# GNN layer with residual layer norm: c2 added by VectorE in halves, scaling by ScalarE, first edge transposes behind the threshold search

**Profile.** The page is one execution under the profiler, slowest core; times in us unless marked ns, Lnnn a source line. Parts: engine busy times, 40 slices in busy tenths (PEclk is TensorE's granted clock), DMA queues, the critical chain, the costliest instruction groups (busy, mean ns, idle before and its releaser), DMA issues.

```text
span 1161.5 us, 27882 instructions
## 1 busy us (share of the span) xinstructions
PE 1097.6 (94%) x6730; PEld 839.7 (72%) x6730; DVE 1003.6 (86%) x3410; ACT 580.3 (50%) x1275; POOL 766.0 (66%) x795
## 2 busy tenths in 40 slices
PE   1779999999999999999999999999999999999982
PEld 1457777777777777777777777777777777777762
DVE  5548988989999989999999999998999999999884
ACT  0145555555555555555555555555555555555531
POOL 6777777777777776776776766766766767764000
PEclk9899999999999999999999999999999999999997
DMA  6259988988888888888888888888888888888661
GB/s 177 69 140 258 256 244 263 262 242 264 253 245 262 247 251 257 245 248 259 248 244 251 257 251 249 253 254 245 254 258 239 256 258 244 254 255 241 190 174 58
DMA packets 276445, 272.23 MB, mean 234 GB/s; under 512 B 35325, under 2 KB 201239, under 8 KB 276415
## 3 DMA queue, kind: packets, MB, share of 16 engines
q1 hardware_dynamic: 197469, 194.17, 58.0%
q0 software_dynamic: 25088, 51.43, 15.2%
q10 hardware_dynamic: 53858, 26.29, 8.1%
HBM read 194.28 MB, written 77.48 MB: 234 GB/s over the span
## 4 chain that ended last, share of the span: by engine, by line
PE 91%; DVE 4%; ACT 1%; DMA 1%; issue 1%; POOL 1%; SPq 0%; ACTq 0%; DVEq 0%; POOLq 0%
PE pZn L639 15%; PE pHn L626 14%; PE pHn L623 14%; PE pM L607 8%; PE pAU L616 7%; PE pXdH L601 7%; PE pXdH L603 7%; PE pXn L595 7%; PE pZn L637 4%; PE pXs L586 4%; PE pXdH L586 4%; DVE stats L995 1%; DMA xd<-in_x_dram,gi 1%; DVE on L1010 1%; DVE on L991 1%
## 5 line engine op out<-in xcount | busy, mean ns | idle before, releaser
L440 POOL DMA_INDIRECT xs<-in_x_dram,gi x392 | 387.4, 988 | 177.1 <-issue 113.9
L440 POOL DMA_INDIRECT xd<-in_x_dram,gi x392 | 374.1, 954 | 119.6 <-issue 115.6
L626 PEld LDWEIGHTS pHn<-lm,agw 128*128 128x128 f32 x1568 | 205.9, 192 | 93.7 <-issue 93.7
L1010 DVE TENSOR_SCALAR on<-on,mv,rstd 128x128 f32<-128x128 f32 x784 | 221.0, 363 | 7.1
L639 PEld LDWEIGHTS pZn<-u,hn 128*128 128x128 f32 x1568 | 206.0, 192 | 7.2
L707 ACT ACTIVATE h<-h,b1c 128x512 f32<-128x512 f32 x98 | 70.8, 722 | 278.3 <-DVE h L959 278.3
L626 PE MATMUL pHn<-lm,agw 128*128 128x128 f32 x1568 | 206.6, 275 | 0.0
L639 PE MATMUL pZn<-u,hn 128*128 128x128 f32 x1568 | 206.6, 275 | 0.0
L623 PE MATMUL pHn<-xnT,u1a 128*128 128x512 f32 x392 | 200.6, 594 | 0.0
L991 DVE TENSOR_TENSOR on<-pZn,xn 128x512 f32<-128x512 f32 x196 | 135.1, 689 | 52.6 <-PE pZn L639 41.9
L731 ACT ACTIVATE hn<-pHn,c1c 128x512 f32<-128x512 f32 x196 | 134.8, 688 | 87.0 <-PE pHn L626 83.7
(11 more groups left out here) (104 smaller groups left out, 1139.9 us busy)
## 6 DMA issues: line engine op xcount, KB each, us to landing
agw<-agu_d SPq DMA_DIRECT2D x784, 64.5 KB
xn<-in_x_dram SPq DMA_DIRECT2D x98, 512.0 KB
out_dram<-on SPq DMA_DIRECT2D x97, 512.0 KB
agu_d<-agu ACTq DMA_DIRECT2D x98, 258.0 KB
wb<-ws_d SPq DMA_DIRECT2D x98, 256.0 KB
mk<-mask_d SPq DMA_DIRECT2D x98, 128.0 KB
xs<-in_x_dram,gi POOLq DMA_INDIRECT x392
xd<-in_x_dram,gi POOLq DMA_INDIRECT x392
```

Source lines behind the costliest of these rows:

```text
L440: pool.indirect_dma_start(rows[:, u, j, :], None, x[:, :], bass.IndirectOffsetOnAxis(ap=gi[:, u, k, j:j + 1], axis=0)).then_inc(gathered[u ...
L626: last = nc.tensor.matmul(pHn[:, :].rearrange("p (g j q) -> p j g q", j=G, q=P // G)[:, j], agw[:, u, b * G + j, 0:D], lm[:, b * G + j, :] ...
L1010: last = nc.vector.tensor_scalar(z[:, g, :], z[:, g, :], mv[:, b, g, 0:1], rstd[:, b, g:g + 1], ALU.subtract, ALU.mult)
```

**Timings so far.**

| What | us |
|---|---|
| median of 3 runs (range) | 1162.82 (1160.92 to 1163.43) |
| profiled execution, its own time | 1163.21 |
| its span | 1161.5 |
| PE busy | 1097.6 (94%) |
| PEld busy | 839.7 (72%) |
| DVE busy | 1003.6 (86%) |
| ACT busy | 580.3 (50%) |
| POOL busy | 766.0 (66%) |

**Computes.**

```python
# x (100000, 128) f32; src, dst (50000,) with dst sorted; w (50000,)
def gnn(h, w, src, dst, W1, b1, W2, b2, U1, c1, U2, c2):
    msg_in = concatenate([h[src], h[dst], w[:, None]], axis=1)
    msg = relu(msg_in @ W1 + b1) @ W2 + b2
    agg = segment_max(msg, dst, num_segments=n)       # 0 where a node has no edge
    upd_in = concatenate([h, agg], axis=1)
    return relu(upd_in @ U1 + c1) @ U2 + c2
out = layernorm(x + gnn(x, ...), axis=-1)             # eps 1e-5, no scale or shift
```

**Modification.** The split of c2 into three bf16 parts, its way through memory, and the product of `ones` with them are removed. Instead c2 is loaded once into all partitions (`c2b`), DVE adds it to the node rows of the next step, writing `on`, in two halves at the end of an iteration (`shift_rows`), and the residual adds `pZn` to `on`. DVE's normalisation (subtract the mean, multiply by 1/std) becomes a tiny operation for the offset -mean/std (`scales`), and ACT applies scale and offset in four activations per half (`normalise`). On ACT the copy of gather indices moves from the start of an iteration to near its end. On PE the transposes of the first gathered rows move behind all `cut_tiles` of the threshold search. Declarations of tensors and semaphores are left out below.

```diff
@@ -63,11 +62,8 @@
         eps2 = sb("eps2", [P, 1])
         mask0 = sb("mask0", [1, 1], bf16)
         ident = sb("ident", [P, P])
-        row2 = sb("row2", [1, D])
-        part2 = sb("part2", [1, 3, D], bf16)
         w1w = sb("w1w", [P, 1])
-        c23 = sb("c23", [P, G * D], bf16)
-        ones = sb("ones", [P, P], bf16)
+        c2b = sb("c2b", [P, D])
 
         ints = sb("ints", [P, 3, CH, P], i32)
         wrow = sb("wrow", [P, CH, P])
@@ -284,12 +279,12 @@
             sp.wait_ge(padded, 1)
             load_edges(src, dst, edge_weight.bitcast(i32), dst_in, src_in, edge_weight_in)
 
-            sp.dma_start(row2[0:1, :], c2.rearrange("(a d) -> a d", a=1)).then_inc(rows_in, 16)
             for t, a in ((w1a, W1[0:D, :]), (w1b, W1[D:2 * D, :]), (w2, W2[:, :]), (u1b, U1[D:2 * D, :]),
                          (u1a, U1[0:D, :]), (u2, U2[:, :])):
                 sp.dma_start(t[:, :], a).then_inc(weights_in, 16)
             for t, a in ((b1c, b1), (b2c, b2), (c1c, c1)):
                 sp.dma_start(t[:, :], a.rearrange("(d a) -> d a", a=1)).then_inc(weights_in, 16)
+            sp.dma_start(c2b[:, :], c2.rearrange("(a d) -> a d", a=1).broadcast_to([P, D])).then_inc(c2_in, 16)
             sp.dma_start(w1w[:, :], W1[2 * D:2 * D + 1, :].rearrange("a d -> d a")).then_inc(weights_in, 16)
 
             sp.wait_ge(flag_ok, 1)
@@ -356,13 +351,6 @@
                     sp.dma_start(out[ds(step * NB, NB), :].rearrange("(b p g) d -> p b g d", b=2, p=P),
                                  on[:, u].rearrange("p (b g) d -> p b g d", b=2)).then_inc(on_out[u], 16)
 
-            sp.wait_ge(zeroed, 1)
-            sp.wait_ge(parts_ok, 1)
-            sp.dma_start(part_d.rearrange("(o c) d -> o (c d)", o=1),
-                         part2[0:1].rearrange("p c d -> p (c d)")).then_inc(parts_out, 16)
-            sp.wait_ge(parts_out, 16)
-            sp.dma_start(c23[0:3, :].rearrange("c (g d) -> c g d", g=G),
-                         part_d.rearrange("c (a d) -> c a d", a=1).broadcast_to([3, G, D])).then_inc(parts_in, 16)
             sp.wait_ge(scratch_out, 16 * 3)
             aux_load(0, 0)
             aux_load(0, 1)
@@ -395,7 +383,6 @@
         @block.gpsimd
         def _(pool):
             pool.memset(ident[:, :], 0.0).then_inc(ident_ok, 1)
-            pool.memset(c23[:, :], 0.0).then_inc(zeroed, 1)
             pool.wait_ge(ident_ok, 1)
             pool.affine_select(out=ident[:, :], in_=ident[:, :], compare_op=ALU.not_equal, fill=1.0, base=0,
                                pattern=[[-1, P]], channel_multiplier=1).then_inc(ident_ok, 1)
@@ -634,10 +621,9 @@
                 pe.wait_ge(hn_ok, n + 1)
                 if not (isinstance(i, int) and n < 2):
                     pe.wait_ge(added, n - 1)
-                nc.tensor.matmul(pZn[b][:, :], ones[:, :], c23[:, :], start=True, stop=False)
                 for j in range(G):
                     last = nc.tensor.matmul(pZn[b][:, j * P:(j + 1) * P], hn[:, b, j * P:(j + 1) * P], u2[:, :],
-                                            start=False, stop=(j == G - 1))
+                                            start=True, stop=True)
                 last.then_inc(n_z, 1)
 
             def iteration(i, u):
@@ -663,15 +649,14 @@
                     node_updates(*node, 1)
 
             pe.wait_ge(tables_ok, 2)
-            transpose_edges(0, 0)
             for g in range(len(CUTS)):
                 cut_tiles(g)
                 if g > 0:
                     count_edges(g - 1)
+            transpose_edges(0, 0)
             count_edges(len(CUTS) - 1)
             pe.wait_ge(tables_ok, 3)
             pe.wait_ge(weights_in, 16 * NW)
-            pe.wait_ge(parts_in, 16)
             run(pe, iteration)
 
 
@@ -734,11 +719,17 @@
                 act.wait_ge(var_ok, 2 * (R * i + u) + b + 1)
                 nc.scalar.activation(std[:, b, :], mv[:, b, :, 1], ACT.Sqrt, bias=eps[:, :]).then_inc(std_ok, 1)
 
+            def normalise(i, u, b):
+                act.wait_ge(offset_ok, 2 * (R * i + u) + b + 1)
+                for g in range(G):
+                    z = on[:, u, b * G + g, :]
+                    last = nc.scalar.activation(z, z, ACT.Identity, bias=offset[:, b, g:g + 1],
+                                                scale=rstd[:, b, g:g + 1])
+                last.then_inc(norm_ok, 1)
+
             def iteration(i, u):
                 node, node_next, node_past = at(i, u, -DELAY), at(i, u, 1 - DELAY), at(i, u, -DELAY - 1)
                 edge_next, edge_past = at(i, u, 1), at(i, u, -1)
-                if real(*at(i, u, R)):
-                    gather_rows(*at(i, u, R))
                 if real(i, u):
                     edge_relu(i, u)
                 if real(*node_past):
@@ -746,6 +737,8 @@
                 if real(*node):
                     node_rows_T(*node, 1)
                     node_relu(*node, 0)
+                if real(*node_past):
+                    normalise(*node_past, 1)
                 if real(*edge_past):
                     if isinstance(i, int) and R * i + u == 1:
                         act.wait_ge(tables_ok, 3)
@@ -759,11 +752,17 @@
                     edge_rows_T(*edge_next)
                 if real(*node_next):
                     node_rows_T(*node_next, 0)
+                if real(*at(i, u, R + 1)):
+                    gather_rows(*at(i, u, R + 1))
+                if real(*node):
+                    normalise(*node, 0)
 
             edge_rows_T(0, 0)
+            gather_rows(1, 0)
             act.wait_ge(weights_in, 16 * NW)
             run(act, iteration)
             root(*at(0, 0, STEPS - 1), 1)
+            normalise(*at(0, 0, STEPS - 1), 1)
 
             act.wait_ge(flag_ok, 2)
             late = act.value_load(flags[0:1, 1:2])
@@ -802,15 +801,7 @@
             nc.vector.memset(ones1[:, :], 1.0)
             nc.vector.memset(tally[:, 0:1], float(P))
             nc.vector.memset(tally[:, 1:2], 1.0)
-            nc.vector.memset(mask0[:, :], NEG)
-            nc.vector.memset(ones[:, :], 1.0).then_inc(consts_ok, 1)
-
-            def three_parts(parts, rest):
-
-                for a, part in enumerate(parts):
-                    link(nc.vector.tensor_copy(part, rest))
-                    if a < 2:
-                        link(nc.vector.tensor_tensor(rest, rest, part, ALU.subtract))
+            nc.vector.memset(mask0[:, :], NEG).then_inc(consts_ok, 1)
 
             dve.wait_ge(dst_in, 16 * 6)
             dve.wait_ge(consts_ok, 1)
@@ -886,11 +877,6 @@
 
             table(1, ends_t[:, 0, :], pXs)
             table(2, ends_t[:, 1, :], pXdH)
-            dve.wait_ge(rows_in, 16)
-            three_parts([part2[:, a] for a in range(3)], row2[:, :])
-            dve.nop(nofuse=True)
-            dve.sem_inc(parts_ok, 1)
-
             link(nc.vector.scalar_tensor_tensor(out=ldf[:, :], in0=flat[1], scalar=float(-SKIP), in1=lastf[:, :],
                                                 op0=ALU.add, op1=ALU.mult))
             nc.vector.tensor_scalar(ldf[:, :], ldf[:, :], float(SKIP), None, ALU.add).then_inc(indices_ok, 1)
@@ -982,14 +968,23 @@
                                         near[:, b, :].rearrange("p (g a) -> p g a", a=1).broadcast_to([P, G, P]),
                                         ALU.is_equal).then_inc(lm_ok, 1)
 
+            def shift_rows(i, u, b):
+
+                dve.wait_ge(xn_in[u], 16 * (i + 1))
+                if b == 0 and reused(i):
+                    dve.wait_ge(on_out[u], 16 * i)
+                half = slice(b * G, (b + 1) * G)
+                nc.vector.tensor_tensor(on[:, u, half, :], xn[:, u, half, :],
+                                        c2b[:, :].rearrange("p (a d) -> p a d", a=1).broadcast_to([P, G, D]), ALU.add
+                                        ).then_inc(shifted, 1)
+
             def residual(i, u, b):
                 z = on[:, u, b * G:(b + 1) * G, :]
                 n = 2 * (R * i + u) + b
                 dve.wait_ge(n_z, n + 1)
-                if b == 0 and reused(i):
-                    dve.wait_ge(on_out[u], 16 * i)
+                dve.wait_ge(shifted, n + 1)
                 nc.vector.tensor_tensor(z, pZn[b][:, :].rearrange("p (g d) -> p g d", g=G),
-                                        xn[:, u, b * G:(b + 1) * G, :], ALU.add).then_inc(added, 1)
+                                        z, ALU.add).then_inc(added, 1)
                 dve.wait_ge(added, n + 1)
                 for g in range(G):
                     last = nc.vector.bn_stats(stats[:, b, g, :], z[:, g, :])
@@ -1000,16 +995,14 @@
                     last = nc.vector.bn_aggr(mv[:, b, g, :], stats[:, b, g, :])
                 last.then_inc(var_ok, 1)
 
-            def normalise(i, u, b):
-                z = on[:, u, b * G:(b + 1) * G, :]
+            def scales(i, u, b):
+
                 n = 2 * (R * i + u) + b
                 dve.wait_ge(std_ok, n + 1)
                 nc.vector.reciprocal(rstd[:, b, :], std[:, b, :]).then_inc(rstd_ok, 1)
```

(24 more changed lines are left out.)

**Estimate beforehand.** The prediction took PE, 500.00 us busy of 500.00, as the bound: 1162.8 - 42 (bias product) - 5 (head) = 1115.8, plus 1 us for small new waits, predicted 1117 us, range 1107 to 1133.

**After the run.** The edit saved 3.8% of the run time.

| What | Before | After |
|---|---|---|
| median, us (range) | 1162.41 (1160.92 to 1163.43), 4 runs | 1118.87 (1116.94 to 1119.21), 4 runs |
| ratio (95% interval) | | 0.9623 (0.9606 to 0.964) |
| profiled execution, us; its span | 1163.21; 1161.5 | 1116.94; 1115.3 |

A forecast was written before the change was run, and what follows sets the result against it.

The forecast's parts named there:

- The product is worth its start-to-start distance, 42 us in all: PE's bias product: 0.22 us to the next start, twice in each of 98 steps, 43 us less about 1 in the tail.
- DVE's lighter load: DVE per step: loses two normalisations of 1.12 us, gains two adds and two tiny operations; some 0.5 us less, no gain counted.
- The danger named: Message product delayed by ACT's in-order scalings and DVE's adds: 0.6 us lost per step against 0.44 saved, about 1178 us; slower 0.05.
- The prices: Per step: DVE's 128x512 adds 0.69 us each, tiny operations about 0.2 us, ACT's eight scalings 2.2 us.
- ACT had the room: ACT: scalings add 2.2 us to about 5.9 us busy in that step; even at twice that it has room.
- The head, 5 us: Start of kernel: search ahead of transposes, first edge weighing some 8 us sooner, gathers take part back; 5 us counted.
- over by the fourth step: Gathers in the head, pace unchanged, would take back part of the some 8 us lead by the fourth step.

**Why the prediction was right in its total, and wrong in how it split it.**

The changed kernel took 1118.9 us, where 1117 us was forecast in a range of 1107 to 1133 us. The saving of 43.5 us has two causes that need each other: PE loses the bias product, and the loop of waits that stood right behind PE is opened, because the first half's normalisation leaves DVE's way to the next message product. Together they take the mean step from 10.99 to 10.55 us. The forecast named the first only. Taking the bias product alone out of the kernel before gave 1140.3 us, 21.5 us less. The changed kernel with the first transposes put back ahead of the threshold search took 1121.1 us, another 19.1 us less. Its transposes moved as well gave 2.3 us more, where the ranges of the two kernels overlap. The shares depend on the order in which they are taken: with the product put back alone the changed kernel took 1152.4 us, so all the rest of the change gives 9.3 us while the product stays, and the product then gives 33.5 us.

**The product is worth its start-to-start distance, 42 us in all: right only once something else gives way, and then 33.5 us by the medians.** The distance of 0.22 us was read rightly. With the product back in the changed kernel the mean step is 10.95 us against 10.55 us, 0.40 us for two products. The medians lie 33.5 us apart, and why not nearer to the 39 us that 98 such steps would make stays open. The Trainium skill, "TensorE: Matmul & The Clock Gate", section "Back-to-back issue gap", gives the isolated gap from one matmul to the next as N / 2.4 + 2.5 ns at the full clock, 216 ns for 512 columns, and a sustained spacing of about 131 ns for a stream of weight loads and matmuls. The trace agrees with the first and not with the second: 0.22 us from the product's start to the next, at a granted clock of 1.00. But in the old order this was not a free gain. The forecast read PE's 500.00 us busy in 500.00 us as the bound and named nothing close behind it. Close to it stood a loop of waits that had to come round once per step: message product, two groups of products, DVE from the first residual through the first normalisation to the second residual and the edge weighing, ReLU on ACT, next message product. Without the product that kernel's step was 10.76 us on the mean, where PE alone needs 10.55 us; with one product more in the loop that makes 10.98 us (an estimate), against PE's 10.95 us and the 10.99 us measured. So the product alone bought half.

**DVE's lighter load was counted as worth nothing: this is the step that failed.** In the forecast it appeared as "0.5 us less per step" with no gain attached. What counted was not the sum of DVE's work but what stood in the loop. The normalisation of the first half, 1.12 us, stood between the two residuals, and the change took it to ACT and left two tiny operations there. What shows it is a kernel in which DVE does all of its old work, and only this normalisation is moved behind the edge weighing: without the product it took 1124.7 us against 1140.3 us in the old order, 15.6 us less, and its mean step is the changed kernel's 10.55 us. So opening the loop is enough for the shorter step. That it makes 15.6 of the 19.1 us in the changed kernel too is inferred, since there the normalisation went to ACT; the other 3.5 us lie outside of the steady steps and weren't taken apart. With the product kept, the same move gave 1157.1 us against 1163.0 us, so in the kernel before the loop already cost about 6 us.

**The danger named was the right place with the wrong sign.** The forecast saw that the message product starts the moment its input is ready, and feared a delay there. The change lightened just that path: the two adds of c2 stand behind the edge weighing, and the scaling between the residuals is gone. At 609 us, in a step of 10.51 us against 10.98 us before, the ReLU still ends 0.22 us before the product that reads it. With the scaling put back on DVE next to the adds the danger is real: 1207.9 us, steps of 11.6 us, and DVE in the chain for 75% of the span.

**The prices.** The adds were priced at 0.69 us and came at a mean of 687 ns. The Trainium skill, "VectorE: DVE Perf Modes", section "The TRN2 errata — SBUF-src ops pay a fixed extra latency per instruction", has an f32 tensor_tensor add take (N + 151) / 0.96 ns, 691 ns for 512 elements; the trace agrees. The eight scalings on ACT were priced at 2.2 us and took 3.3 us, 1.66 us for four. ACT had the room, as said: 168 us busy in 200.

**The head, 5 us, was in the right range.** The search no longer waits for gathered rows, and the first running maximum starts 7.4 us earlier (46.00 to 38.59 us). That gathers would take part back was right, but not that it would be over by the fourth step. The last gather on the chain that ended last is that of the tenth step, landing at 113 to 118 us. With the transposes put back in front, the distance to the changed kernel is 7.6 us at the first running maximum and still at the fourth, 5.5 us at the tenth, and at the end 2.3 us in the medians and 5.4 us in the profiled spans; how much of the 5 us is real isn't settled.

That the total fits is luck in part: 42 us were counted for a product that alone gives 21.5 us, and nothing for a relief that lets the rest of the change give 19.1 us more.

**What to carry to other kernels.**

An engine that is busy in all of a stretch shows what ends last, not by how much. Before a saving on it is counted in full, add up the longest loop of waits through the other engines that has to close once per step, and compare it with the engine's new sum. An operation whose result nobody waits for, as a normalisation ahead of a store, belongs behind the ones that feed the full engine: moved so, the same work gave 15.6 us without the bias product and 5.9 us with it. Two such savings don't add up from what each gives alone (21.5 and 5.9 us); together they gave 38.3 us (1163.0 to 1124.7 us).

A lead won in the head of a pipeline can be taken back in part by a stream that runs at its own pace. Here gathers issued from the start on, one per 1.25 us, took 2 of 7.6 us.

**What the runs showed of the hardware.**

Four activations on ACT of 128 x 128 f32 with scale and bias per partition took 1.66 us together and 490 ns each on the mean, while one of 128 x 512, a ReLU, took 0.72 us. The same four scalings on DVE took 1.12 us. The Trainium skill, "VectorE: DVE Perf Modes", section "The TRN2 errata — SBUF-src ops pay a fixed extra latency per instruction", says that operations that read SBUF pay a fixed latency per instruction on VectorE and ScalarE, so that many small tiles pay it many times; these rows agree in kind: four small activations took more than twice as long as one on as many elements.
